# Four graph layers on eight cores: label masks before the Wd product, label counts on TensorE, and a new order of steps

## The chip, the cores and the metric

One Trainium2 chip, all eight of its NeuronCores. Each core works on its own four of the 32 samples and never speaks to another. The metric is the device time of the slowest core in microseconds. The engines are called PE (TensorE), DVE (VectorE), ACT (ScalarE), POOL (GpSimd) and SP (SyncE, which here only issues DMAs); PEld is PE's weight load.

## The reference, cut to what matters

The input is `x` (32 x 256 x 256) and a 0/1 adjacency `adj` (32 x 256 x 256, int32). Four layers follow one another on each sample:

```python
x = L0(x, adj, adj)   # layer norm, 8-head masked attention with an edge bias, MLP with gelu
x = L1(x, adj)        # 8-head masked attention, layer norm
x = L2(x, adj)        # one-head masked attention with D = 256, layer norm
x = L3(adj, adj, x)   # aggregation by label, gated update, layer norm
```

L2, after the scores: `w = softmax(sc)`, `out = w @ V`, `y = x + out @ Wo + bo`, layer norm. L3 is the layer that the change is mostly about:

```python
labels = jnp.arange(1, 5)
mask = (adj[None] == labels[:, None, None, None]).astype(dt)
weight = mask / (jnp.sum(mask, axis=-1, keepdims=True) + 1e-8)
agg = jnp.einsum('dbmn,bnh->bmdh', weight, hid).reshape(B, N, 4 * H)
out = jax.nn.relu(agg @ Wd.T + bd)
r = sigmoid(out @ Wri.T + bri + hid @ Wrh.T + brh)
z = sigmoid(out @ Wzi.T + bzi + hid @ Wzh.T + bzh)
n = tanh(out @ Wni.T + bni + r * (hid @ Wnh.T + bnh))
out = layernorm((1 - z) * n + z * hid)
```

All four labels are worked through, whatever values `adj` holds.

## The kernel before

A core holds two samples at a time (s = 0, 1) and does two rounds. A step is a name with its sample and indices, as `("agg", 0, 2)`. The list `STEPS` (line 78) gives one order of all steps of a core; `walk` (line 431) goes through it once per engine, and each engine executes the part of each step that it has a function for. So the list fixes by hand the order of instructions on every engine and of the DMAs on SP, and it interleaves the attention of one sample with the last layers of the other. Handoffs are semaphores: `wait(sem, key)` waits for as many increments as steps of that name have been passed, `after(sem, step)` for those up to one given step. A wait blocks everything that stands later on the same engine.

Matrices are kept in two parts: a high one, rounded to `fp32r`, and a low one, the remainder. A product of two such matrices is three matmuls per 128 x 128 block (high-high, high-low, low-high), made by `products` (line 1241: lines 1245, 1247 and, after the low part is there, 1252). The ACT copy that makes most high parts is line 753, the transposes are matmuls with the identity.

The late layers run for a sample in these steps:

- `turn`, `turn_low`: four transposes of the layer's rows (line 1347); ACT copies the bank to the high part, DVE makes the low part (line 1030).
- `a2`, `score2`, `turn_p2`: scores of layer two, their softmax without its division, and the transpose of the probabilities.
- `z2` (line 1497): four fp32 products of 128 x 256, each two matmuls in the trace (line 1503), with the features in the partitions. ACT makes the high part, DVE (`z2_low`, line 1146) the low. `proj(s, "vo2")` multiplies by the folded V and O matrix; DVE divides by the softmax sum while it adds the residual (line 1093, two instructions). Layer norm follows: `stats`, `centre`, `norm`.
- `turn_adj` (line 1519), `masks` (line 1153): the adjacency is transposed and compared with 1 to 4, four masks.
- `count` (line 1159): on DVE, eight compare-and-add instructions over the rows of `adjf` (line 1164), then epsilon and reciprocal; it stands in the early part of a round.
- `wd(s, d)` for each of four labels: `hid @ Wd_d` in banks 6 and 7, 12 matmuls; ACT rounds it (line 753, `hh`), `wd_low` (line 1112) makes the low part. `agg(s, d)`: 8 matmuls with the mask as the stationary operand (line 1546); DVE scales by the reciprocal count, one per partition, and sums in `y` (lines 1182, 1186).
- `turn_out` (line 1556): four transposes of the sum; `relu` on ACT reads them (line 856), POOL rounds (line 661), DVE takes the low part (line 1100). `gates_hid`, `gates_out`, `gates`, `cand`, `turn_back` and the last layer norm follow.

In the second round of s = 1 (`t.far`) the late steps use banks 0 to 3 and the places of early weights, so that both samples' last layers can overlap. The weights come through a ring of two buffers in the tile `rc`; POOL splits each into high and low (lines 595, 598).

On SP, `load_adj(s, 1)` waits for `turn_adj` and `count`, `load_x(s, 1)` for `turn` and `residual`. At the start SP issues adjacency, columns, x, layer-norm rows and the weights q, k, v; PE runs 22 warming transposes (line 1297) before the first turn.

Of the kernel before, what the change touches and what calls it, by code (L numbers as in the profile page):

```python
# [55 lines left out]
for _n in DRAM:  # L56
# [25 lines left out]
    ("first_low", "q0"), ("turn", 0, "in"), ("load_second",), ("first", "v0"), ("first_low", "k0"),  # L82
    ("turn_low", 0, "in"), ("prep_mask", 0), ("first_low", "v0"), ("qk", 0, 0), ("load_adj", 1, 0), ("count", 0),
    ("qk_low", 0, 0), ("second",), ("pair", 0, 0, 0), ("score", 0, 0, 0), ("score", 0, 0, 1), ("stats", 1, "in"),
    ("centre", 1, "in"), ("split", "w1", 3), ("load_ring",), ("split", "w2", 1), ("residual", 0, "in"), ("v", 0, 0),
    ("pair", 0, 0, 1), ("turn_p", 0, 0, 0), ("score", 0, 0, 2), ("norm", 1, "in"), ("turn_p", 0, 0, 1),
    ("score", 0, 0, 3), ("turn", 1, "in"), ("pair", 0, 0, 2), ("turn_low", 1, "in"), ("turn_p", 0, 0, 2),
    ("split", "w1", 1), ("score", 0, 0, 4), ("qk", 1, 0), ("score", 0, 0, 5), ("pair", 0, 0, 3), ("qk_low", 1, 0),
    ("turn_p", 0, 0, 3), ("score", 0, 0, 6), ("prep_copy", 1), ("score", 0, 0, 7), ("pv", 0, 0, 3), ("prep_bias", 1),
    ("turn_p", 0, 0, 4), ("v", 1, 0), ("split", "w2", 0), ("turn_p", 0, 0, 6), ("split", "w1", 2), ("recip_turn", 0, 0),  # L90
    ("turn_p", 0, 0, 5), ("pair", 1, 0, 0), ("prep_zero", 0), ("recip", 0, 0), ("prep_edge", 1), ("turn_p", 0, 0, 7),
    ("prep_mask", 1), ("score", 1, 0, 0), ("score", 1, 0, 1), ("pv", 0, 0, 7), ("heads", 0, 0), ("split", "w2", 2),
    ("split", "w1", 0), ("heads_low", 0, 0), ("pair", 1, 0, 1), ("turn_p", 1, 0, 0), ("score", 1, 0, 3),
    ("score", 1, 0, 2), ("proj", 0, "o0"), ("turn_p", 1, 0, 1), ("pair", 1, 0, 2), ("split", "q1", 0),
    ("turn_p", 1, 0, 2), ("stats", 0, "mid"), ("turn_p", 1, 0, 3), ("split", "w2", 3), ("residual", 0, "mid"),
    ("centre", 0, "mid"), ("norm", 0, "mid"), ("turn", 0, "norm"), ("score", 1, 0, 4), ("turn_low", 0, "norm"),
    ("score", 1, 0, 5), ("count", 1), ("pv", 1, 0, 3), ("up", 0, 0), ("pair", 1, 0, 3), ("split", "k1", 0),
    ("up", 0, 1), ("up", 0, 2), ("up", 0, 3), ("up_low", 0, 0), ("down", 0, 0), ("score", 1, 0, 6), ("down", 0, 1),
# [1549 lines left out]
```

## Time and profile before

| | us |
|---|---|
| median of 3 runs | 384.13 (383.67 to 385.95) |
| the profiled execution | 383.91 |
| its span, first to last instruction of the slowest core | 381.8 |
| spans of its eight cores | 374.1 to 381.8 |

The page describes one execution on core 5. Times in rows count from the span's start. A matmul's busy time includes its pipelined end, so several in a row overlap.

### The profile page before, as it was taken

Reading aid. Unit: us, or ns where it says so; the run is one execution under the profiler, and the core shown is the slowest. Engines: PE = TensorE matmul, PEld = TensorE weight load, DVE = VectorE, ACT = ScalarE, POOL = GpSimd, SP = SyncE. Lnnn points to the kernel's source line nnn. Section 1 sums busy time; section 2 is a strip of 40 time slices with the busy share of each in tenths; the row PEclk is TensorE's granted clock in tenths of the full one; section 3 lists DMA queues with packets and bytes.
Section 4 is the critical chain, followed back from the end, with each engine's and each line's share of the span. In section 5 each row is a group of like instructions: output and inputs, shape, how many; then the busy total and the mean of one; then the engine's idle time right before and its main releaser. Section 6 shows DMA issues by size and latency. Waiting matters only on the chain. (4 is left out here: it accounts for less than half of the span.)

```text
span 381.8 us, 7341 instructions; the slowest of 8 cores (374.1 to 381.8 us)
## 1 busy us (share of the span) xinstructions
PE 329.6 (86%) x2670; PEld 289.8 (76%) x2670; DVE 254.3 (67%) x768; ACT 208.2 (55%) x538; POOL 138.7 (36%) x164
## 2 busy tenths in 40 slices
PE   5678879898997788999789998997999987998981
PEld 4557648887995668988669986996987667998980
DVE  3985588457547578767779859548355858675745
ACT  1366756666765463344645358666796872414330
POOL 2329873600366616635100473500230121104251
PEclk9598987999999899996999999999799998999996
DMA  6920110113022211001000000000000000000001
GB/s 167 321 94 27 58 51 15 47 29 109 3 58 82 58 55 29 2 0 30 28 2 0 30 0 2 29 2 2 0 3 2 0 2 1 3 2 0 2 0 55
DMA packets 7763, 13.32 MB, mean 35 GB/s; under 512 B 816, under 2 KB 3888, under 8 KB 7600
## 3 DMA queue, kind: packets, MB, share of 16 engines
q1 hardware_dynamic: 7728, 12.87, 11.3%
q8 instruction: 21, 0.34, 0.3%
q14 instruction: 14, 0.11, 0.1%
HBM read 11.81 MB, written 1.05 MB: 34 GB/s over the span
## 5 line engine op out<-in xcount | busy, mean ns | idle before, releaser
L783 ACT ACTIVATE S<-S,nmax 128x256 f32<-128x256 f32 x128 | 63.6, 499 | 14.4 <-DVE nmax L1051 13.9
L604 POOL TENSOR_TENSOR rstd<-rstd,power 128x2 f32<-128x2 f32 x20 | 16.2, 808 | 137.3 <-DVE rstd L996 137.3
L1051 DVE CUSTOM_DVE_ANT_0 S<-bank,nb 128x256 f32<-128x256 f32 x128 | 47.6, 419 | 12.2 <-PE bank L1382 12.0
L1245 PE MATMUL bank<-tTh,WH 128*128 128x256 f32 x176 | 50.8, 315 | 3.6 <-DVE WL L915 3.1
L1395 PE MATMUL bank<-ident,S 128*128 128x128 f32 x256 | 42.2, 286 | 8.4 <-ACT PT L753 6.3
L753 ACT ACTIVATE PT<-bank 128x512 f32<-128x512 f32 x64 | 37.7, 589 | 20.6 <-PE bank L1395 18.6
L1247 PE MATMUL bank<-tTh,WL 128*128 128x256 f32 x176 | 48.4, 302 | 0.0
L1245 PEld LDWEIGHTS bank<-tTh,WH 128*128 128x128 f32 x176 | 36.9, 210 | 7.1 <-issue 5.1
L1395 PEld LDWEIGHTS bank<-ident,S 128*128 128x128 f32 x256 | 29.2, 143 | 16.8 <-ACT PT L753 9.9
L1247 PEld LDWEIGHTS bank<-tTh,WL 128*128 128x128 f32 x176 | 37.0, 210 | 0.0
L1245 PE MATMUL bank<-WH,tTh 128*128 128x256 f32 x120 | 32.6, 303 | 2.1 <-ACT tTh L753 1.9
L661 POOL TENSOR_SCALAR hh<-hf 128x512 fp32r<-128x512 f32 x19 | 12.2, 641 | 54.8 <-ACT hf L803 25.4
L1247 PE MATMUL bank<-WL,tTh 128*128 128x256 f32 x120 | 30.8, 288 | 0.0
L1252 PE MATMUL bank<-tTl,WH 128*128 128x256 f32 x176 | 30.2, 296 | 0.0
L1100 DVE TENSOR_TENSOR hl<-hf,hh 128x512 fp32r<-128x512 f32 x19 | 15.4, 816 | 18.8 <-POOL hh L661 18.8
L1245 PEld LDWEIGHTS bank<-WH,tTh 128*128 128x128 f32 x120 | 23.3, 194 | 4.9 <-issue 2.1
L1252 PEld LDWEIGHTS bank<-tTl,WH 128*128 128x128 f32 x176 | 26.3, 205 | 0.0
L1382 PE MATMUL bank<-kh,qh 32*128 32x256 f32 x128 | 22.1, 341 | 4.5 <-DVE kl L1039 3.1
L1347 PE MATMUL bank<-ident,nx 128*128 128x128 f32 x64 | 14.0, 328 | 12.0 <-DVE nx L1023 11.9
L598 POOL TENSOR_TENSOR WL<-rc,WH 128x512 fp32r<-128x512 f32 x18 | 23.8, 1320 | 1.5
L783 ACT ACTIVATION_READ_ACCUMULATOR S<-S,nmax 128x1 f32 x128 | 24.2, 189 | 0.0
L1247 PEld LDWEIGHTS bank<-WL,tTh 128*128 128x128 f32 x120 | 23.5, 196 | 0.0
(235 smaller groups left out, 871.7 us busy)
## 6 DMA issues: line engine op xcount, KB each, us to landing
rc<-weights SPq DMA_DIRECT2D x22, 256.0 KB, 2.7
rowv<-rows SPq DMA_DIRECT2D x1, 1536.0 KB, 12.4
adjb<-adj SPq DMA_DIRECT2D x4, 256.0 KB, 2.9
xin<-x SPq DMA_DIRECT2D x4, 256.0 KB, 4.1
out<-res_y SPq DMA_DIRECT2D x4, 256.0 KB, 2.2
S<-weights SPq DMA_DIRECT2D x3, 256.0 KB, 7.7
hf<-weights SPq DMA_DIRECT2D x1, 512.0 KB, 12.6
res_y<-weights SPq DMA_DIRECT2D x1, 512.0 KB, 14.2
```

Of the source, the lines that this page charges most:

```text
L598: e.tensor_tensor(lo, part, f32(hi), ALU.subtract).then_inc(split_lo, 1)
L604: e.tensor_tensor(rstd[:, s, :], rstd[:, s, :], power[:, :], ALU.pow).then_inc(rstd_ok, 1)
L753: e.activation(dst, src, ACT.Copy).then_inc(done, 1)
L783: e.activation(S[:, h % SLOTS, r, :], S[:, h % SLOTS, r, :], ACT.Exp, bias=nmax[:, h % SLOTS, r:r + 1], scale=-1.0, accum_out=rsum[:, r, h ...
L1051: e.tensor_tensor_reduce(S[:, h % SLOTS, r, :], halved(h % 2)[:, r, :], nbias[s][a][:, r, :], 1.0, 3.3e38, ALU.add, ALU.min, nmax[:, h % S ...
L1100: tt(half_lo(t)[:, slot, :], half_f(t)[:, slot, :], f32(half_hi(t)[:, slot, :]), ALU.subtract).then_inc(done, 1)
L1245: e.matmul(dst, lh, rh, start=first and n == 0, stop=False, skip_group_check=True)
L1247: e.matmul(dst, *other, start=False, stop=False, skip_group_check=True)
L1252: ins = e.matmul(dst, *low, start=False, stop=last and n == len(terms) - 1, skip_group_check=True)
L1347: ins = e.transpose(halved(bk(t, 4))[:, c, r * P:r * P + P], rows[:, s, r, c * P:c * P + P], ident[:, :])
L1382: ins = e.matmul(halved(one % 2)[:, r, :], left[p:p + HD, s, c, r * P:r * P + P], right[p:p + HD, s, c, :], start=n == 0, stop=n == 2)
L1395: ins = e.transpose(halved(2)[:, k, r * P:r * P + P], S[:, h % SLOTS, r, k * P:k * P + P], ident[:, :])
```

## The change

Layer two: `z2` produces rows (samples' nodes in the partitions) instead of features, DVE divides by the softmax sum there, the result is transposed by a `turn(s, "z2")`, and `proj(s, "vo2")` only adds the residual. Layer three: `hid` is split once (`hidden`: high on POOL, low on DVE); `agg(s, d)` multiplies it by the mask, which is now the moving operand, DVE scales by the reciprocal counts, which now lie along the free dimension, POOL makes the high part, `agg_low` the low one; `wd(s, d)` adds its products for all four labels in bank 4, features in the partitions, and `relu` reads that bank. `turn_out` is gone. `count` is 16 matmuls of a mask with two columns of ones; `count_low` makes the reciprocals and spreads each over 128 elements in the tiles `V` and `xin`, `spread` transposes these (8 transposes), ACT copies them to `rc` (far: `PT`), after the last weight split. `load_x(s, 1)` waits for `spread`; `load_adj(s, 1)` no longer waits for the counts. One small DVE instruction writes the columns of ones. The whole list of steps has another order.

```diff
 STEPS = [
-    ("first", "q0"), ("first", "k0"), ("load_adj", 0, 0), ("load_cols",), ("prep_copy", 0), ("load_x", 0, 0),
-    ("gains",), ("stats", 0, "in"), ("warm", 22), ("load_ln",), ("load_first", "q0"), ("load_first", "k0"),
-    ("prep_bias", 0), ("centre", 0, "in"), ("load_first", "v0"), ("load_x", 1, 0), ("norm", 0, "in"), ("prep_edge", 0),
...
+    ("load_x", 0, 0), ("stats", 0, "in"), ("load_ln",), ("first", "q0"), ("load_adj", 0, 0), ("centre", 0, "in"),
+    ("norm", 0, "in"), ("turn", 0, "in"), ("prep_copy", 0), ("load_first", "q0"), ("load_cols",), ("prep_bias", 0),
+    ("warm", 22), ("gains",), ("load_first", "k0"), ("first_low", "k0"), ("first_low", "q0"), ("prep_edge", 0),
+    ("load_first", "v0"), ("load_x", 1, 0), ("first_low", "v0"), ("load_adj", 1, 0), ("first", "k0"),
+    ("turn_low", 0, "in"), ("first", "v0"), ("prep_mask", 0), ("qk", 0, 0), ("stats", 1, "in"), ("split", "w1", 1),
...
+    ("norm", 1, "l2"), ("hidden", 1), ("turn_p", 0, 0, 7), ("turn", 1, "l2"), ("pv", 0, 0, 7), ("turn_low", 1, "l2"),
+    ("agg", 1, 0), ("agg", 1, 1), ("load_x", 1, 1), ("agg_low", 1, 0), ("stats", 1, "in"), ("gates_hid", 1, "r"),
+    ("prep_edge", 1), ("prep_bias", 1), ("wd", 1, 0), ("prep_zero", 0), ("agg_low", 1, 1), ("agg", 1, 2),
...
+    ("pv", 1, 1, 7), ("heads", 1, 1), ("heads_low", 1, 1), ("z2", 0),
+    ("proj", 1, "o1"), ("stats", 1, "l1"), ("turn", 0, "z2"), ("count", 0), ("turn_low", 0, "z2"), ("count_low", 0),
+    ("centre", 1, "l1"), ("norm", 1, "l1"), ("proj", 0, "vo2"), ("spread", 0, 1), ("residual", 1, "l1"),
+    ("turn", 1, "l1"), ("stats", 0, "l2"), ("spread", 0, 0), ("turn_low", 1, "l1"), ("centre", 0, "l2"),
+    ("turn_adj", 1), ("norm", 0, "l2"), ("a2", 1), ("hidden", 0), ("score2", 1), ("masks", 1), ("agg", 0, 0),
...
@@ SP
                     wait(res_ok, "residual", alone=True)
+                    wait(spread_mm, "spread", alone=True)
                 e.dma_start(xin[:, s, :, :], x_v[2 * ahead + s]).then_inc(x_in[s], 16)
@@ POOL
+            def hidden(s):
+                wait(norm_ok, "norm", 2, alone=True)
+                e.tensor_scalar(flat(hidh[s]), flat(nx[:, s, :, :]), 1.0, 0.0, ALU.mult, ALU.add).then_inc(hid_hi, 1)
+            def agg(s, d):
+                if d >= 2:
+                    after(wd_mm, ("wd", s, d - 2))
+                wait(agg_ok, "agg", alone=True)
+                high(d % 2, agg_hi)
@@ ACT
-            def z2(s):
-                wait(z2_mm, "z2")
-                copy(flat(tT_hi(t)[:, 0, :, :]), bank[:, bk(t, 4), :], z2_hi)
-            def wd(s, d):
+            def spread(s, p):
+                e.wait_ge(split_lo, len(SPLITS))
+                wait(spread_mm, "spread")
+                copy(flat(counts(t)[:, 2 * p:2 * p + 2, :]), bank[:, bk(t, 6 + p), :], spread_ok)
@@ DVE
-                if name == "vo2":
-                    wait(rec2_ok, "z2")
-                    for r in range(RT):
-                        op = stt(y[:, s, r, :], halved(bk(t, 5))[:, r, :], rec2[t.far][:, r:r + 1], res[:, s, r, :], ALU.mult, ALU.add)
...
+                for r in range(RT):
+                    tsc(y[:, s, r, :], halved(bk(t, 5))[:, r, :], rec2[t.far][:, r:r + 1], None, ALU.mult).then_inc(z2_ok, 1)
+            def count_low(s):
+                wait(cnt_mm, "count")
+                tsc(rcnt[t.far][:, :], bank[:, bk(t, 6), 0:LABELS * RT * CW:CW], AGG_EPS, None, ALU.add).then_inc(cnt_eps, 1)
+                wait(cnt_eps, "count")
+                e.reciprocal(rcnt[t.far][:, :], rcnt[t.far][:, :]).then_inc(rc_ok, 1)
+                wait(rc_ok, "count")
+                for p in range(2):
+                    some = rcnt[t.far][:, 2 * RT * p:2 * RT * (p + 1)]
+                    e.tensor_copy(rspread[s][p], some.unsqueeze(2).to_broadcast([P, 2 * RT, P])).then_inc(rcol_ok, 1)
             def agg(s, d):
...
+                tt(half_f(t)[:, d % 2, :].rearrange("p (c m) -> p c m", c=DC), halved(bk(t, 6 + d % 2)),
+                   counts(t)[:, d, :].unsqueeze(1).to_broadcast([P, DC, D]), ALU.mult).then_inc(agg_ok, 1)
@@ PE
+            def count(s):
+                wait(mask_ok, "masks", LABELS)
+                for l in range(LABELS):
+                    for r in range(RT):
+                        at = (l * RT + r) * CW
+                        for k in range(DC):
+                            ins = e.matmul(bank[:, bk(t, 6), at:at + CW], masks_of(t, s)[l][:, k, r * P:r * P + P], ones_r[:, :],
+                                           start=k == 0, stop=k == DC - 1)
+            def spread(s, p):
+                wait(rcol_ok, "count_low", 2, 1 - p)
+                for n in range(2 * RT):
+                    ins = e.transpose(bank[:, bk(t, 6 + p), n * P:n * P + P], rspread[s][p][:, n, :], ident[:, :])
+            def agg(s, d):
...
+                            ins = e.matmul(halved(bk(t, 6 + d % 2))[:, c, :], half[:, k, c * P:c * P + P], masks_of(t, s)[d][:, k, :],
             def wd(s, d):
...
+                terms = [(halved(bk(t, 4))[:, m, :], w2("wd", DC * d + c, m * P, P), (half_hi(t)[:, d % 2, c * D:c * D + D], half_lo(t)[:, d % 2, c * D:c * D + D]))
+                         for c in range(DC) for m in range(DC)]
+                ins = products(terms, "right", lambda: after(agg_lo, ("agg_low", s, d)), d == 0, d == LABELS - 1)
-            def turn_out(s):
```

## Rows read from the trace of the kernel before

**Rows 1.** The cores: span of each and its mean granted clock.
```profile
core 5: 381.8 us, clock 0.938
```

**Rows 2.** The page: busy time of the engines; the chain's shares by engine.
```profile
PE 329.6 (86%) x2670; PEld 289.8 (76%) x2670; DVE 254.3 (67%) x768; ACT 208.2 (55%) x538; POOL 138.7 (36%) x164
...
PE 26%; DVE 6%; issue 3%; POOL 2%; ACT 1%; POOLq 0%; DVEq 0%
```

**Rows 3.** Windows of the late layers: length, busy us of each engine, granted clock, DMA.
```profile
124.00:162.00 38.00, 32.21 (x253) 28.74 (x254) 27.63 (x79) 18.13 (x48) 20.18 (x23) 0.96 0.13 36
186.00:212.00 26.00, 22.84 (x193) 20.12 (x191) 21.18 (x69) 13.93 (x38) 1.65 (x2) 1.00 0.03 11
320.00:371.00 51.00, 49.02 (x380) 47.16 (x380) 32.16 (x74) 17.12 (x37) 13.77 (x15) 0.97 0.00 1
```

**Rows 4.** Timeline of PE: start, length of the merged run, instruction and count.
```profile
141.81 1.07 PE L1412 MATMUL bank<-PT,V 128*32 128x256 f32 x16
...
148.55 0.63 PE L1546 MATMUL bank<-hh,qh 128*128 128x256 f32 x4
...
363.98 0.60 PE L1556 MATMUL bank<-ident,res_y 128*128 128x128 f32 x4
```

**Rows 5.** Groups by line and shape, PE and PEld: busy us, mean ns.
```profile
L1556 PE MATMUL bank<-ident,res_y 128*128 128x128 f32 x16 | 2.5, 276 | 0.1
...
L1546 PE MATMUL bank<-hh,qh 128*128 128x256 f32 x12 | 1.9, 280 | 0.0
...
L1412 PEld LDWEIGHTS bank<-PT,V 128*32 128x32 f32 x256 | 7.1, 112 | 8.1 <-issue 4.0 <-ACT PT L753 0.9
...
L1503 PEld LDWEIGHTS bank<-hf,nx 128*128 128x128 f32 x24 | 4.3, 189 | 1.1 <-ACT hf L753 0.4
```

**Rows 6.** Groups by line and shape, DVE.
```profile
L1100 DVE TENSOR_TENSOR hl<-hf,hh 128x512 fp32r<-128x512 f32 x19 | 15.4, 816 | 18.8 <-POOL hh L661 18.8
L1164 DVE TENSOR_SCALAR_CACHE_REDUCE marks<-adjb 128x256 f32<-128x256 f32 x32 | 13.4, 419 | 1.0
...
L1186 DVE SCALAR_TENSOR_TENSOR res_y<-bank,rcnt,res_y 128x256 f32<-128x256 f32 x24 | 10.4, 476 | 1.7 <-PE bank L1546 1.5
...
L1112 DVE TENSOR_TENSOR hl<-bank,hh 128x512 fp32r<-128x512 f32 x12 | 8.2, 686 | 4.5 <-ACT hh L753 4.5
...
L1061 DVE COPY nx<-rec 128x512 f32<-128x512 f32 x8 | 5.2, 644 | 0.3
...
L1164 DVE DVE_READ_ACCUMULATOR marks<-adjb 128x1 f32 x32 | 2.6, 82 | 0.0
```

**Rows 7.** Groups by line and shape: ACT's rounding of `wd`, POOL's rounding.
```profile
L753 ACT ACTIVATE hh<-bank 128x512 fp32r<-128x512 f32 x12 | 7.1, 595 | 13.9 <-PE bank L1252 12.2 <-PE bank L1546 1.8
...
L661 POOL TENSOR_SCALAR hh<-hf 128x512 fp32r<-128x512 f32 x19 | 12.2, 641 | 54.8 <-ACT hf L803 25.4 <-ACT hf L856 17.0 <-PE bank L1252 10.8
```

**Rows 8.** The tile `xin`: time from issue to landing of its four loads.
```profile
DMA to landing us min/median/max: 2.7/4.1/8.8
```

**Rows 9.** Timeline of the first 22 us: start, length, engine, instruction, idle time before.
```profile
1.52 4.96 PE L1297 MATMUL bank<-ident 128*128 128x128 f32 x22 [1.52 <-POOL ident L577]
...
7.15 0.75 DVE L989 BATCH_NORM_STATS2 st<-xin 128x6 f32<-128x256 f32 x2 [1.98 <-DMA xin<-x]
...
10.16 1.35 ACT L721 ACTIVATE WH<-S 128x512 fp32r<-128x512 f32 x2 [7.94 <-DMA S<-weights]
...
12.02 2.35 DVE L915 SCALAR_TENSOR_TENSOR WL<-S,WH 128x512 fp32r<-128x512 f32 x2
...
20.88 0.88 DVE L1039 SCALAR_TENSOR_TENSOR kl<-bank,colv,kh 128x256 fp32r<-128x256 f32 x2 [0.55 <-ACT kh L770]
...
21.81 0.39 PE L1382 MATMUL bank<-kh,qh 32*128 32x256 f32 x2 [0.82 <-DVE kl L1039]
```

**Rows 10.** Windows at the start; columns as in rows 3.
```profile
6.50:10.00 3.50, 0.01 (x1) 0.01 (x1) 2.54 (x9) 0.00 (x0) 1.39 (x2) 0.99 0.96 278
...
14.50:18.90 4.40, 4.38 (x20) 4.40 (x21) 4.16 (x17) 0.84 (x2) 0.00 (x0) 0.50 0.97 314
```

More of the change, by code:

```diff
@@ L84 @@
[L84 to L98, printed above, removed]
@@ L124 @@
-    ("agg", 0, 1), ("wd", 0, 3), ("recip", 1, 1), ("wd_low", 0, 3), ("agg", 0, 2), ("turn_p", 1, 1, 4), ("agg", 0, 3),
-    ("recip_turn", 1, 1), ("norm", 0, "in"), ("turn_p", 1, 1, 7), ("turn_out", 0), ("relu", 0), ("gates_hid", 0, "r"),
-    ("turn", 0, "in"), ("gates_hid", 0, "zn"), ("turn_low", 0, "in"), ("relu_low", 0), ("count", 0), ("split", "zi", 0),
-    ("gates_out", 0), ("pv", 1, 1, 7), ("gates", 0), ("qk", 0, 0), ("turn_adj", 1), ("heads", 1, 1), ("qk_low", 0, 0),
-    ("heads_low", 1, 1), ("pair", 0, 0, 0), ("cand", 0), ("load_adj", 1, 1), ("score", 0, 0, 1), ("score", 0, 0, 0),
@@ new lines @@
+    ("score2", 0), ("prep_copy", 0), ("pair", 1, 1, 3), ("pv", 1, 1, 3), ("split", "zi", 0), ("turn_p2", 0),
+    ("keeps", 1), ("score", 1, 1, 7), ("score", 1, 1, 6), ("masks", 0), ("turn_p", 1, 1, 5), ("z2", 0), ("count", 0),
+    ("count_low", 0), ("turn", 0, "z2"), ("turn_low", 0, "z2"), ("prep_edge", 0), ("split", "ni", 0),
+    ("turn_p", 1, 1, 4), ("proj", 0, "vo2"), ("turn_p", 1, 1, 6), ("recip", 1, 1), ("stats", 0, "l2"),
+    ("turn_p", 1, 1, 7), ("pv", 1, 1, 7), ("centre", 0, "l2"), ("spread", 0, 1), ("spread", 0, 0), ("norm", 0, "l2"),
@@ new lines @@
+    ("agg", 0, 3), ("gates_hid", 0, "r"), ("agg_low", 0, 2), ("count_low", 1), ("proj", 1, "vo2"), ("stats", 1, "l2"),
+    ("wd", 0, 2), ("spread", 1, 0), ("spread", 1, 1), ("agg_low", 0, 3), ("gates_hid", 0, "zn"), ("wd", 0, 3),
+    ("centre", 1, "l2"), ("norm", 1, "l2"), ("hidden", 1), ("relu", 0), ("agg", 1, 0), ("turn", 1, "l2"),
+    ("turn_low", 1, "l2"), ("agg_low", 1, 0), ("relu_low", 0), ("agg", 1, 1), ("agg", 1, 2), ("agg_low", 1, 1),
+    ("wd", 1, 0), ("gates_out", 0), ("agg_low", 1, 2), ("gates", 0), ("agg", 1, 3), ("gates_hid", 1, "r"), ("wd", 1, 1),
@@ L183 @@
+    ("wd", 1, 2), ("cand", 0), ("wd", 1, 3), ("relu", 1), ("gates_hid", 1, "zn"), ("agg_low", 1, 3), ("turn_back", 0),
+    ("relu_low", 1), ("stats", 0, "fin"), ("gates_out", 1), ("gates", 1), ("centre", 0, "fin"), ("cand", 1),
+    ("norm", 0, "fin"), ("turn_back", 1), ("stats", 1, "fin"), ("centre", 1, "fin"), ("store", 0), ("norm", 1, "fin"),
+    ("store", 1),
 ]
-LATE = ["turn_adj", "a2", "score2", "masks", "turn_p2", "z2", "z2_low", "wd", "wd_low", "agg", "turn_out",
+LATE = ["turn_adj", "a2", "score2", "masks", "turn_p2", "count", "count_low", "z2", "spread", "hidden", "agg", "agg_low", "wd",
@@ L1106, in up_low, with agg_low @@
                 low(j % 2, up_lo)
[L1108 to L1112 removed]
+            def agg_low(s, d):
+                after(agg_hi, ("agg", s, d))
+                low(d % 2, agg_lo)
             def mlp_sum(s):
```

291 lines of the change are left out of this document (136 added, 155 removed), and 3 rows, old and new, of the table STEPS.

## The prediction

> **What bounds the kernel now.** I read the cores first. The profiled core is the slowest, 381.8 us at a granted clock of 0.938 [rows 1], while the fastest took 374.1 us: the slowest core sets the metric, and part of its time is spent with the granted clock at its lower level, 1.2 instead of 2.4 GHz. Second, the busy shares and the chain that ended last: PE 86%, DVE 67%, ACT 55%, POOL 36%, and PE is the largest part of the chain [rows 2]. A busy PE is not one at its peak, so the third view is the stages where the changed code runs. Its four instances on a core (two samples in each of two rounds) lie at 124 to 162 us, 186 to 212 us, and together at 320 to 371 us. PE is busy for 32.2 of 38, 22.8 of 26 and 49.0 of 51 us there; DVE for 27.6, 21.2 and 32.2 [rows 3]. In the last stage, then, PE has 2 us of idle time and DVE 19; in the two earlier ones PE has 5.8 and 3.2 us. What is added to PE at the end can hardly hide, and what DVE is spared there is worth little. After 371 us follows a tail of gates, layer norm and store that neither version changes.
>
> **The change on PE, per sample.** Counting instructions in the diff: the 48 products with Wd and the 32 with the masks stay, only in the other order. `turn_out` (4 transposes) goes; `turn(s, "z2")` (4) and `spread` (8) come, and `count` as 4 x 2 x 2 = 16 products of 2 columns. Net: 8 transposes and 16 narrow products more.
> A transpose: four in a row span 0.60 us and one lasts 0.276, so they start (0.60 - 0.27) / 3 = 0.11 us apart. A product with a mask: four span 0.63 us, one lasts 0.280, so 0.117 us apart, with 256 columns [rows 4, 5]. Eight transposes are 0.87 us.
> The trace has no product of 2 columns. From above: it does not cost more than the same stationary mask with 256 columns, 0.117 us. From below: the sixteen matmuls of P and V, which load only 32 columns each, span 1.07 us, (1.07 - 0.38) / 15 = 0.046 us apart [rows 4]. Which end is nearer depends on the load. A load of 128 columns lasts 189 ns and one of 32 columns 112 ns, both of them fp32 [rows 5]: 0.80 ns per column, or 0.103 us for 128, beside a fixed part that overlaps. Each of the 16 narrow products loads a different 128-column piece of a mask, so I take 0.11 us: 1.76 us per sample, and 0.7 to 1.9 as bounds.
> On this the Trainium skill has two rules on one page. "TensorE: Matmul & The Clock Gate", section "LDWEIGHTS (loading the stationary operand)", lets the load time follow the columns loaded, 107 ns for 128; the slope above agrees. The section "Back-to-back issue gap" lists an issue floor near 25 ns for 1 to 64 moving columns, by which the 16 would cost 0.4 us, and the total below would be 4 us less; no row here shows such a spacing with full loads.
> Sum on PE: 0.87 + 1.76 = 2.63 us per sample, 10.5 us in four (bounds 6.4 to 11).
>
> **How much of it is on the path.** In the last stage two samples bring 5.3 us; I let 1.0 go into the 2.0 us of idle time, so 4.3. In 186 to 212 us: 2.2 of 2.6, the idle time there being in short waits for other engines. In 124 to 162 us, with 5.8 us idle: half, 1.3. Together 7.8 us (0 to 11).
>
> **DVE, ACT and POOL, per sample.** DVE is spared 8 counting instructions (0.42 and an accumulator read of 0.08 that overlaps in part, so 0.46), 4 `wd_low` of 0.69, 8 `agg` of 0.48, `z2_low` of 0.69, and two `proj` of 0.48 [rows 6]: 3.7 + 2.8 + 3.8 + 0.7 + 1.0, with three small ones about 12.4 us. It gets 4 `agg` over 512 elements (0.69, as `wd_low`, which also takes one operand from the bank), 4 `agg_low` and `hidden` (0.69 to 0.82, with POOL beside it or not), 2 spreading copies of 0.64, 2 scalings of 0.48 in `z2`, a `turn_low` and a `proj` of 0.69 [rows 6]: 2.8 + 3.8 + 1.3 + 1.0 + 1.4, with three small ones 10.7 us. DVE: -1.7 us. ACT loses five copies of 0.60 and gains three: -1.2 us. POOL gains five roundings of 0.64 [rows 7]: +3.2 us, and it has 18 us free in the first stage and 37 in the last [rows 3]. This relief counts only where PE waited for DVE or ACT, in the first round: I take -0.9 us of the 5.8 us relieved there (0 to -5).
>
> **Chains.** `z2`: between the probabilities and the layer-two output come a reciprocal and two scalings (0.16 + 0.87 us), four transposes (0.6 with their latency), less 0.2 in `proj`: 1.4 us, with handoffs 1.6. In the new order each such step has PE work behind it (`proj(1,"o1")`, `count`, `spread`, `turn_adj`, `a2` of the other sample), so nothing is counted. `agg`: the last mask product was followed by two sums on DVE, transposes and relu; before it stood ACT 0.60 and DVE 0.69. Now it is followed by DVE 0.69, POOL 0.64, DVE 0.75, and the last four products; relu then reads the bank directly. That is about 0.7 us shorter and lies under `wd` of the earlier labels. `masks` to `agg` is new: 1.76 + 1.7 + 0.6 + 1.2 us on PE, DVE, PE, ACT, 5.2 us in all before the first weighting; the order puts `agg(s,0)` and `agg(s,1)`, 1.9 us, and other steps into it. Nothing, up to 1.6 us per sample.
>
> **Moved transfers.** `load_x(s,1)` now waits for `spread`, since `xin` holds half of the spread counts, and for the turn of layer two. On SP `load_adj(1,1)` and the stores are queued behind. A load of x takes 2.7 us at least [rows 8]; for s = 1 the step `stats(1,"in")` stands two steps later on DVE, with about 2.9 us of DVE work issued between. I take +0.5 us (0 to 3.2 for both). Afterwards `prep_edge`, `agg_low(1,1)` and their readers would be late.
>
> **The start.** Now x lands at 7.15 us, behind adjacency and columns; PE warms up until 6.5, rests, and runs `qk(0,0)` from 14.5 us at half clock, which began at 12.0 us with two low halves on DVE (2.35 us); the first pair comes at 21.8 us [rows 9, 10]. In the changed order x is issued first, and the 22 warming transposes (4.96 us) stand after the turn of x, so they fill the time until the weights are split. The weights land at 10.2 us either way, since the transfer engines are 0.96 busy from 6.5 to 10 us [rows 10]. On DVE then come two low halves (to 13.7 us), `prep_edge` and the third (to 15.5), `turn_low` (to 16.2); the last parts of `qk` follow at 16.2, 0.5 us for q and, at full clock, 1.4 for k; ACT's two halves of k and DVE's (0.88) with handoffs, 1.9 us together, end at 20.0. So -1.8 us. Bounds: -3.5 if the clock and x come earlier, +0.5 if `qk` is still at half clock.
>
> **Sum.** 7.8 - 0.9 + 0.5 - 1.8 = +5.6 us. The profiled execution took 383.9 us, 381.8 of it the span: 389.5. The median shown, 384.13, is 0.2 above that execution: 389.7 us, 1.5% slower. A measurement of this kernel can tell about 1% from no change, 3.8 us.
>
> **Rivals.**
> 1. The narrow products are cheap and the gaps take the rest. At 0.046 us the 64 products cost 4.1 us less; with the share on the path of 0.75, -3.1; if half a microsecond more goes into idle time at each of two stages, -1.0: 385.6 us. For it: PE's idle time in the first two stages, 9.0 us. Against it: the slope of the loads. The floor of the skill's second rule belongs to this case. Chance 0.22.
> 2. Faster: DVE paces the late stages, PE only looks full because a matmul's end is modelled. Then the 1.7 us of relief counts and the PE work does not. The place is the handoff to DVE after each group in `wd`, `agg`; with three samples' worth, -5.1, and the start: 383.9 - 5.1 - 1.8 + 0.5 = 377.5, with the 0.2 377.7 us. It decides as soon as DVE's idle time in the last stage is below PE's. Against it: 18.8 us idle on DVE, 2.0 on PE [rows 3]. Chance 0.10.
> 3. The longer handoffs show. If each sample's z2 chain and the way from `masks` to the weighting stand open by 1.6 us: 389.7 + 6.4 = 396.1 us. For it: each step passes PE, ACT, DVE, POOL in turn, and engines take their work strictly in the listed order. Against it: the fillers named. Chance 0.18.
>
> **How the numbers follow.** The forecast has 0.50, by itself 386 to 394. Slower by over 1% (above 388.0): 0.8 of the forecast's 0.50, a tenth of rival 1, nearly all of rival 3: 0.59. Faster by over 1% (under 380.3): rival 2 and a crumb of rival 1, 0.11. Within 1%: 0.30. The range 381 to 398 leaves out rival 2 and the end of rival 3.
>
> **What would show it.** Right: in 320 to 371 us, moved on by some 4 us, PE still above 95% busy; 64 products of 2 columns starting about 0.11 us apart; the first pair near 20 us; DVE in total 6 to 7 us less, ACT about 5 less, POOL 13 more; the tail after the last `gates_out` as long as now. Wrong: narrow products at 0.05 us or less (rival 1); PE with many waits on DVE or POOL in the last stage (rival 3); a last stage no longer than now in spite of the added instructions (rival 2). `stats(1,"in")` waiting over 1.5 us for x, or a first pair after 22 us, would break single terms.

## The result and the profile after

The changed kernel takes 1.0116 times as long as before, with a 95% interval of 1.0071 to 1.0162. The kernel is slower, by about 1%. Forecast: 389.7 against 384.13 us, a ratio of 1.0145, inside the interval. In part of the executions (seven of the twelve of the changed kernel) some cores ran at a lower granted clock, about 0.89 where the others had 0.96; the ratios leave such executions out, except that of a_cnt2, which had no other, and a_cnt32 and after_again, with one other each, have no ratio.

So a second measure is used below: "span per core" is the median span over all cores, in all executions of a kernel, whose granted clock was at least 0.91. By it before has 378.6 us and the changed kernel 382.5 us, +3.9 us. Where two such figures are compared with a ±, it is a 95% interval over executions.

The profiled execution took 386.8 us. Its cores:

```profile
core 4: 385.0 us, clock 0.950
...
die 0 (median of its cores): 382.5 us, clock 0.960
die 1 (median of its cores): 383.8 us, clock 0.957
```

The page, busy time of the engines and the engines' shares of the chain that ended last:

```profile
PE 336.8 (87%) x2766; PEld 297.9 (77%) x2766; DVE 254.5 (66%) x705; ACT 203.1 (53%) x530; POOL 153.3 (40%) x184
...
PE 19%; issue 12%; DVE 4%; POOL 3%; ACT 2%; POOLq 0%; DVEq 0%
```

Beside [rows 2]: 96 instructions more on PE, as counted (24 per sample); POOL +14.6 us and ACT -5.1 us, as forecast (13 and 5); DVE +0.2 us with 63 instructions fewer, where 6 to 7 us less were forecast. The granted clock of this slowest core is higher than in [rows 1], 0.950 against 0.938, so the clock's mean does not explain a longer time.

The late stages, in windows with the columns of [rows 3] (the slowest core again; the second and third stage are now longer):

```profile
124.00:162.00 38.00, 35.90 (x277) 31.86 (x276) 26.96 (x68) 13.04 (x36) 19.12 (x23) 0.90 0.11 29
...
186.00:225.00 39.00, 36.53 (x304) 32.87 (x300) 28.67 (x65) 14.92 (x39) 15.41 (x17) 1.00 0.05 15
...
320.00:374.00 54.00, 51.96 (x422) 50.24 (x421) 37.13 (x79) 14.86 (x33) 21.19 (x26) 1.00 0.00 1
372.00:385.00 13.00, 2.94 (x20) 2.33 (x18) 7.95 (x17) 1.75 (x4) 4.09 (x5) 0.71 0.12 40
```

In 124 to 162 us PE's idle time has gone from 5.8 to 2.1 us. Not all of that is added work: the granted clock in this window is 0.90 instead of 0.96, and at the lower level the same work keeps PE busy for longer. The last stage reaches to 374 us with PE 96% busy, and the tail behind it is as long as before (11.0 us after 374, 10.8 after 371 there).

Now one run of narrow products, in PE's timeline and by the products' own line, with min/median/max in ns:

```profile
318.21 0.58 PE L1543 MATMUL bank<-ones_r,qh 128*128 128x2 f32 x4
318.65 0.58 PE L1543 MATMUL bank<-ones_r,ql 128*128 128x2 f32 x4
```
```profile
L1543 PEld LDWEIGHTS bank<-ones_r,ql x16: 192/192/192, 135.5 to 332.4; 128*128 128x128 f32 x16
L1543 PE MATMUL bank<-ones_r,ql x16: 250/250/250, 135.6 to 332.4; 128*128 128x2 f32 x16
```

Four of them span 0.58 us and one lasts 0.250, so they start (0.58 - 0.25) / 3 = 0.11 us apart. The next four begin 0.44 us after the first four. Two columns are moved, and the piece costs as much as with 256 columns [rows 4]: what the two have in common is the load of 128 columns, 192 ns long and overlapped. The products that load 32 columns and move 256 start 0.046 us apart [rows 4]. So the spacing goes with the columns loaded.

The start, in the timeline (columns as in [rows 9]; brackets are idle time before, or the time of the releaser):

```profile
3.80 0.75 DVE L1009 BATCH_NORM_STATS2 st<-xin 128x6 f32<-128x256 f32 x2 [3.80 <-DMA xin<-x]
...
7.61 4.83 PE L1307 MATMUL bank<-ident 128*128 128x128 f32 x22
...
13.05 0.36 PE L1255 MATMUL bank<-tTh,WH 128*128 128x256 f32 x1 [0.60 <-DVE WL L935]
...
17.57 0.88 DVE L1059 SCALAR_TENSOR_TENSOR kl<-bank,colv,kh 128x256 fp32r<-128x256 f32 x2 [0.34 <-ACT kh L796]
18.50 0.39 PE L1395 MATMUL bank<-kh,qh 32*128 32x256 f32 x2 [0.98 <-DVE kl L1059]
```

x comes 3.4 us earlier, and the first pair starts at 18.5 us instead of 21.8.

For the whole path one can follow the steps that both kernels share. The start of the `pair` steps (products of q and k with 32 rows), median over the eight cores of the two profiled executions, in us:

```
                                 before   after   difference
round 0, first pair                21.2    18.2      -3.0
round 0, third pair                29.3    24.0      -5.3
round 0, layer 1, s=1, first      115.4   111.1      -4.4
round 1, layer 0, s=1, first      223.7   223.1      -0.7
round 1, layer 1, s=1, first      290.1   290.6      +0.5
round 1, last pair                299.3   303.3      +4.0
end                               379.4   382.6      +3.2
```

So the changed kernel is 4.4 us ahead when the late layers of the first round begin, loses 3.7 us across their two stages, 1.2 us more before 290 us, and 2.7 us from there to the end. (Some of the intervals are moved by reordering: the last pair stands in another place of the list.)

### The profile page after: what moved, and what is told of

It is laid out like the page before. It is cut to its first block and busy times, and to the rows that moved or that the text cites. A ratio compares the mean times of both kernels' runs of the same rounds, so it can differ in the third digit from the quotient of the medians.

```text
span 385.0 us, 7494 instructions; the slowest of 8 cores (380.1 to 385.0 us)
## 1 busy us (share of the span) xinstructions
PE 336.8 (87%) x2766; PEld 297.9 (77%) x2766; DVE 254.5 (66%) x705; ACT 203.1 (53%) x530; POOL 153.3 (40%) x184
## 5 line engine op out<-in xcount | busy, mean ns | idle before, releaser
L779 ACT ACTIVATE PT<-bank 128x512 f32<-128x512 f32 x66 | 39.1, 592 | 31.0 <-PE bank L1408 24.8
L1408 PE MATMUL bank<-ident,S 128*128 128x128 f32 x256 | 43.6, 294 | 8.4 <-ACT PT L779 7.2
L1113 DVE TENSOR_TENSOR hl<-hf,hh 128x512 fp32r<-128x512 f32 x31 | 26.5, 855 | 31.2 <-POOL hh L672 31.2
L672 POOL TENSOR_SCALAR hh<-hf 128x512 fp32r<-128x512 f32 x31 | 20.7, 668 | 64.7 <-PE bank L1262 21.0
L1408 PEld LDWEIGHTS bank<-ident,S 128*128 128x128 f32 x256 | 30.3, 148 | 16.1 <-ACT PT L779 12.5
L779 ACT ACTIVATE tTh<-bank 128x512 fp32r<-128x512 f32 x21 | 12.5, 594 | 23.3 <-PE bank L1360 23.2
L1360 PEld LDWEIGHTS bank<-ident,nx 128*128 128x128 f32 x64 | 7.4, 151 | 19.7 <-DVE nx L1043 12.9
L1255 PE MATMUL bank<-WH,tTh 128*128 128x256 f32 x72 | 19.9, 307 | 2.0 <-ACT tTh L779 1.2
L1255 PE MATMUL bank<-hh,WH 128*128 128x256 f32 x84 | 21.1, 285 | 0.3 <-POOL hh L672 0.3
```

What stands on the lines that cost most here:

```text
L672: e.tensor_scalar(half_hi(t)[:, slot, :], half_f(t)[:, slot, :], 1.0, 0.0, ALU.mult, ALU.add).then_inc(done, 1)
L779: e.activation(dst, src, ACT.Copy).then_inc(done, 1)
L1113: tt(half_lo(t)[:, slot, :], half_f(t)[:, slot, :], f32(half_hi(t)[:, slot, :]), ALU.subtract).then_inc(done, 1)
L1255: e.matmul(dst, lh, rh, start=first and n == 0, stop=False, skip_group_check=True)
L1360: ins = e.transpose(halved(bk(t, 4))[:, c, r * P:r * P + P], rows[:, s, r, c * P:c * P + P], ident[:, :])
L1408: ins = e.transpose(halved(2)[:, k, r * P:r * P + P], S[:, h % SLOTS, r, k * P:k * P + P], ident[:, :])
```

## The experiments

Kernels with a name in a_ start from the changed kernel, those in b_ from the kernel before. What the first ones had to tell apart: is it the added work on PE (my theory), or the longer handoffs, or neither?

**after_again**: the changed kernel once more, with no edit, on another chip, which the next three share.

> The changed kernel as it is, to have it on the same chip as the three beside it. Both theories: 1.007 to 1.016 times the kernel before, narrow products 0.112 us apart, first pair near 18.5 us.

Its lowest time was 388.7 us, beside a median of 384.97 for before (+1.0%). Span per core 382.2 us, against 382.5 in the first measurement. The level of the changed kernel is the same on another chip.

**a_cnt2**: one narrow product for each k instead of sixteen per sample; all eight counts take the first one's value, and seven are left out.

```diff
-                for l in range(LABELS):
-                    for r in range(RT):
+                for l in range(1):
+                    for r in range(1):
```

> The changed kernel without 14 of the 16 narrow products of each sample: only the count of label 1 in the first half of the rows is made, and all eight columns use it, so the counts are wrong. On PE 14 x 0.112 = 1.57 us less per sample, 6.3 us in four. Theory PE (added PE work lies on the path with a share near 0.7): 4.4 us less than the changed kernel, 1.2%, about as fast as the kernel before. Rival waits (the added work fills idle time, the loss comes from longer handoffs): under 1.5 us less, 0.4%.

Span per core 378.6 us, 3.8 ±1.2 less than the changed kernel and no more than before. (Its ratio, 1.0192 [1.0151, 1.0233], is the exception named in the result section and says nothing on this question.) Removed were 14 products per sample, 56 x 0.112 = 6.3 us of PE: 3.8 of it came back, 0.6. Taking the narrow products out gives back as much as the changed kernel lost in all. That is a net figure: b_pe below shows that the added work costs more, and that something else gains.

**a_cnt32**: each narrow product twice; the counts stay the same.

```diff
-                for l in range(LABELS):
+                for l in [n for n in range(LABELS) for _ in range(2)]:
```

> The changed kernel with each narrow product made twice: 16 x 0.112 = 1.79 us more PE work per sample, 7.2 us in four, nothing else. Theory PE: 5 us more than the changed kernel, 1.3%. Rival waits: under 2 us more.

Its lowest time was 399.4 us, span per core 395.4 us: +13 us for 64 x 0.112 = 7.2 us of products. That is more than the added work. The granted clock per core fell from 0.959 to 0.934, and the windows around two doubled runs show where (core 4; the columns are those of [rows 3]: after the length PE's busy time, and the granted clock third from the end):

```profile
132.00:136.00 4.00, 4.00 (x21) 3.70 (x21) 2.13 (x6) 1.19 (x2) 0.00 (x0) 0.54 0.00 0
...
331.00:337.00 6.00, 6.00 (x53) 5.95 (x52) 4.11 (x10) 2.08 (x6) 1.23 (x2) 1.00 0.00 0
337.00:341.00 4.00, 4.00 (x17) 3.53 (x17) 1.17 (x4) 0.00 (x0) 0.00 (x0) 0.57 0.00 0
```

From 331 to 337 us PE is busy all the time with 53 instructions and the clock is full; in the 4 us behind, the granted clock is 0.57, that is mostly 1.2 GHz, and PE is as busy with 17. Such a fall stands within 4 us behind 31 of the 32 doubled runs in the profiled execution (four runs on each of eight cores). So the narrow products may cost more than their spacing; this led to a_cnt256.

**a_z2old**: layer two's z2 and its projection as before the change (high and low halves straight from the bank, the division after the projection, no `turn` of z2).

```diff
-    ("count_low", 0), ("turn", 0, "z2"), ("turn_low", 0, "z2"), ("prep_edge", 0), ("split", "ni", 0),
+    ("count_low", 0), ("z2_hi", 0), ("z2_low", 0), ("prep_edge", 0), ("split", "ni", 0),
...
+                if name == "vo2":
+                    wait(rec2_ok, "z2")
+                    for r in range(RT):
+                        op = stt(y[:, s, r, :], halved(bk(t, 5))[:, r, :], rec2[t.far][:, r:r + 1], res[:, s, r, :], ALU.mult, ALU.add)
```

> The changed kernel with layer two's z2 as before: features in the partitions, no turn of z2, the division in proj. PE 4 transposes less per sample (0.44 us, 1.7 in four), the chain from probabilities to proj shorter by about 1.6 us. Theory PE: 1.2 to 2 us less than the changed kernel, 0.3 to 0.5%. Rival chains (the longer z2 chain stands open): up to 6 us less, 1.6%. If the chain is hidden and the PE work too: no difference.

Ratio 1.0087 [1.0031, 1.0143], span per core 381.8 us: 0.7 ±1.2 less than the changed kernel. Four transposes per sample (1.7 us in all) and the longer chain (1.6 us per sample, 6.4 in all, by rival 3) went, and next to nothing came back. Had the longer chain stood open, 6 us would have come back. The longer handoffs of z2 are hidden, as forecast; rival 3 loses this half of its case.

**a_cnt256**: the same count, but each product moves 256 columns of ones instead of 2.

```diff
-        ones_r = sb("ones_r", [P, CW], F32R)
+        ones_r = sb("ones_r", [P, 2, P], F32R)
...
-                            ins = e.matmul(bank[:, bk(t, 6), at:at + CW], masks_of(t, s)[l][:, k, r * P:r * P + P], ones_r[:, :],
+                            ins = e.matmul(bank[:, bk(t, 6), at:at + D], masks_of(t, s)[l][:, k, r * P:r * P + P], ones_r[:, :, :].rearrange("p a b -> p (a b)"),
```

> The changed kernel with 256 columns of ones in each narrow product instead of 2; the 14 or so columns that the next product does not overwrite hold the same counts. Queue theory (a narrow product costs its 0.112 us of queue time and nothing else): a product then starts 0.117 instead of 0.112 us after the last, 64 x 0.005 = 0.3 us longer. Clock theory (a run of 2-column products, the array nearly empty, is followed by a fall of the granted clock, as at 134 to 142 us in the changed kernel and not with 14 of 16 products gone): the fall at 134 to 142 us is gone, the mean clock of an undisturbed core rises from 0.959 to about 0.965 and the kernel is 1 to 2 us shorter, although it does more.

Ratio 1.0044 [0.9990, 1.0099], span per core 381.4 us at a clock of 0.965: moving 128 times as much, it is 1.1 ±0.8 us faster by the span (the intervals of the two ratios overlap). The products' price does not fall with fewer columns. What differs is the clock behind them. The windows on core 0 of the changed kernel, then of a_cnt256, around the first run of the products:

```profile
130.00:134.00 4.00, 3.41 (x27) 2.77 (x25) 2.85 (x11) 1.61 (x5) 0.00 (x0) 0.99 0.00 0
134.00:138.00 4.00, 3.58 (x16) 3.37 (x16) 1.89 (x5) 0.72 (x2) 0.00 (x0) 0.59 0.01 4
```
```profile
134.00:138.00 4.00, 3.66 (x32) 3.45 (x32) 2.07 (x7) 1.09 (x2) 0.00 (x0) 1.00 0.00 0
138.00:142.00 4.00, 2.63 (x30) 1.57 (x28) 3.66 (x12) 1.19 (x2) 0.88 (x1) 1.00 0.02 4
```

On five of the eight cores of the changed kernel the clock falls to 0.57 to 0.59 for some 4 us between 133 and 142 us although PE was busy before; on none in a_cnt256 or a_cnt2. What the fall costs can be read between two pairs that enclose it, the last before it and the next (near 127 and 168 us): 41.5 to 41.8 us on the five cores, 40.1 to 40.2 on the three others. But at the end the five have a median span of 382.7 us and the three of 382.5, for the three met the lower clock elsewhere, with means of 0.956 to 0.964. The 1.5 us are shown for this stretch, not for the end.

**b_pe**: the kernel before, with the 16 narrow products and 8 transposes added per sample and read by nothing. The narrow products take the mask's own first two columns; nothing else is changed.

```diff
+            def extra(s):
+                wait(mask_ok, "masks", LABELS)
+                for l in range(LABELS):
+                    for r in range(RT):
+                        for k in range(DC):
+                            e.matmul(bank[:, bk(t, 6), 2 * (l * RT + r):2 * (l * RT + r) + 2], masks_of(t, s)[l][:, k, r * P:r * P + P],
+                                     masks_of(t, s)[0][:, k, 0:2], start=k == 0, stop=k == DC - 1)
+                for n in range(8):
+                    e.transpose(bank[:, bk(t, 6), n % 4 * P:n % 4 * P + P], ident[:, :], ident[:, :])
```

> The kernel before with the changed kernel's extra PE work and nothing else: per sample 16 products of a mask with 2 columns and 8 transposes of the identity, none of which is read, behind z2_low (for the last sample behind gates_out of the other). 16 x 0.112 + 8 x 0.109 = 2.66 us per sample, 10.7 us in four. Theory PE (share near 0.6 to 0.75 on the path): 6.4 to 8 us more than the kernel before, 1.7 to 2.1%. Rival waits (the added work fills idle time, the change's loss is from its handoffs): under 2 us more, 0.5%.

Ratio 1.0261 [1.0200, 1.0321], span per core 388.7 us: +10.0 us (384.4 x 0.0261 gives the same), and the added work is 64 x 0.112 + 32 x 0.109 = 10.7 us. Its groups by line and shape:

```profile
L1513 PE MATMUL bank<-qh,ql 128*128 128x2 f32 x16 | 2.3, 250 | 0.0
...
L1516 PE MATMUL bank<-ident 128*128 128x128 f32 x32 | 4.4, 279 | 0.0
```

In the old order, then, about nine tenths of the work on PE end up in the time (10.0 ±1.2 of 10.7 us). It is not spread evenly. Against before, the pairs' starts stand at -0.8 us near 133 us, +0.7 near 172, -0.3 near 187, +6.2 near 202, +4.3 near 304, and the end at +9.7. The second sample's 2.7 us of work alone thus cost over 6 us; b_pe256 below shows why. And the changed kernel, with the same work on PE, gained about 6 us somewhere else.

**b_start**: the kernel before with the start in the changed order. The first 27 steps are those of the changed kernel; the low half of qk and the first pair follow at once, without the steps (most of them of s = 1) that the changed kernel puts between. The count of s = 0 stands behind the second score.

```diff
-    ("first", "q0"), ("first", "k0"), ("load_adj", 0, 0), ("load_cols",), ("prep_copy", 0), ("load_x", 0, 0),
...
+    ("load_x", 0, 0), ("stats", 0, "in"), ("load_ln",), ("first", "q0"), ("load_adj", 0, 0), ("centre", 0, "in"),
...
+    ("second",), ("pair", 0, 0, 0), ("score", 0, 0, 0), ("score", 0, 0, 1), ("count", 0), ("stats", 1, "in"),
```

> The kernel before with the first 31 steps in the changed kernel's order (x issued first, warming transposes behind the first turn), the counting instructions of sample 0 behind its first two scores, and all else as before. Start theory: the first pair comes at 18.5 to 19 us instead of 21.2, and what is won there stays: 2 to 3 us less than the kernel before, 0.5 to 0.8%. Rival (the win is lost again, since the attention steps behind it wait for something else): the first pair is early, the end is not, under 0.5 us.

Ratio 1.0016 [0.9985, 1.0046]; span per core 380.3 us, 1.7 more than before. The first pair comes at 18.0 us, 3.2 earlier, but the third at 29.8, 0.5 later than before. In DVE's timeline the eight counting instructions stand from the first of them to the reciprocal behind the last:

```profile
20.62 0.41 DVE L1164 TENSOR_SCALAR_CACHE_REDUCE marks<-adjb 128x256 f32<-128x256 f32 x1
...
24.52 0.20 DVE L1171 RECIPROCAL rcnt<-rcnt 128x8 f32<-128x8 f32 x1
```

They hold DVE for 4.1 us where it is what the scores wait for, and eat the 3.2 us won.

**a_acthigh**: the high part of `agg` rounded by ACT's copy instead of POOL.

```diff
-                wait(agg_ok, "agg", alone=True)
-                high(d % 2, agg_hi)
+                wait(agg_ok, "agg")
+                copy(half_hi(t)[:, d % 2, :], half_f(t)[:, d % 2, :], agg_hi)
```

> The changed kernel with the high part of each agg rounded on ACT instead of POOL. POOL loses 16 roundings of 0.64 us, ACT gets 16 copies of 0.60. Handoff theory (the way DVE, POOL, DVE of agg stands open, or POOL beside DVE stretches DVE's own work): 1 to 3 us less than the changed kernel. Theory PE (what bounds is PE's work): no difference beyond 0.5 us.

Ratio 1.0181 [1.0112, 1.0250], span per core 387.2 us: 4.8 us slower than the changed kernel, which neither theory had. ACT's and DVE's groups:

```profile
L770 ACT ACTIVATE hh<-hf 128x512 fp32r<-128x512 f32 x12 | 7.6, 632 | 23.9 <-DVE hf L1195 13.8 <-PE bank L1262 10.2
```
```profile
L1113 DVE TENSOR_TENSOR hl<-hf,hh 128x512 fp32r<-128x512 f32 x31 | 25.7, 829 | 31.2 <-POOL hh L672 28.7 <-ACT hh L770 2.5
L1113 DVE TENSOR_TENSOR WL<-S,WH 128x512 fp32r<-128x512 f32 x5 | 3.4, 690 | 6.4 <-POOL WH L672 3.5 <-ACT WH L770 2.8
```

DVE's subtraction is hardly shorter in the large group (829 instead of 855 ns), but in that of the last sample it falls from 1208 to 690 ns, and DVE in total from 254.5 to 248.8 us: the half of the handoff theory on POOL and DVE is borne out, only not in the time. ACT, which takes its steps in the listed order, stands 23.9 us before these twelve copies, for DVE's scaled sum and for the bank; the softmax and the copies behind wait with it. More stretches at half clock follow (about 301 to 306 and 334 to 340 us). That the waits make the 4.8 us is the likely reading, not a shown one: no further run took them apart.

**b_start_late**: as b_start, with the count of s = 0 behind the last score of its first layer.

```diff
-    ("turn_p", 0, 1, 4), ("down", 1, 2), ("score", 0, 1, 7), ("turn_p", 0, 1, 5), ("down", 1, 3), ("split", "wd", 0),
+    ("turn_p", 0, 1, 4), ("down", 1, 2), ("score", 0, 1, 7), ("count", 0), ("turn_p", 0, 1, 5), ("down", 1, 3), ("split", "wd", 0),
```

> The kernel before with the changed kernel's start, as b_start, but with the eight counts of sample 0 in the first round moved behind its last score of layer one, near 105 us. In b_start the counts held DVE from 20.6 to 24.7 us, and the third pair came no earlier than in the kernel before. Theory (the start's win is real and was paid back to the counts on DVE): the third pair comes at 25 to 27 us instead of 29.3, and an undisturbed core ends 2 to 3 us earlier than in the kernel before. Rival (the order of the attention steps behind the start takes it back whatever DVE does): under 0.5 us.

Ratio 1.0000 [0.9958, 1.0042]. Now the third pair keeps 3.4 us and at 99.5 us there are still 2.3. Then the counts come in DVE's timeline, and after them the lead is gone (-0.1 us at the pair near 120 us, +0.4 at the next):

```profile
103.49 0.41 DVE L1164 TENSOR_SCALAR_CACHE_REDUCE marks<-adjb 128x256 f32<-128x256 f32 x1
...
107.39 0.20 DVE L1171 RECIPROCAL rcnt<-rcnt 128x8 f32<-128x8 f32 x1
```

**b_start_cnt1 and b_cnt1**: b_start, and the kernel before, with one counting instruction per sample instead of eight (seven counts are left out, all take the first one's value).

```diff
-                for l in range(LABELS):
-                    for r in range(RT):
...
+                tsc(marks[:, :], adjf[s][:, 0, :], 1.0, 0.0, ALU.is_equal, ALU.add, accum_out=cnt1[s][:, :]).then_inc(cnt_ok, 1)
```

> b_start with one counting instruction instead of eight per sample; the seven other counts are left out and all use the first. DVE has 7 x 0.46 = 3.2 us less per sample. Theory: the start's win of about 3 us stays, and the relief in the later rounds adds 0 to 3: 3 to 6 us less than the kernel before. Rival: under 1 us.

> The kernel before, in its own order, with one counting instruction instead of eight per sample; the seven others are left out. It prices DVE's relief alone, 12.9 us of DVE work in four samples. Theory PE (DVE off the path, the first counts hidden beside qk at half clock): 0 to 1.5 us less. Rival DVE (DVE paces): 3 us less or more.

b_start_cnt1: 0.9935 [0.9899, 0.9970], span per core 376.6 us, -2.0 us. b_cnt1: 0.9993 [0.9960, 1.0026], 378.4 us, -0.2 us. The start alone brings nothing, the relief of DVE alone nothing, both together 2 to 2.5 us (both kernels leave seven counts out, so this prices the work and is no version to use). In b_start_cnt1 the lead is 3.2 us at the first pair, 1.4 to 2.0 up to 133 us and 2.6 at 221 us: it holds through both attention layers.

**b_pe256**: b_pe with the sixteen added products over all 256 columns of the first mask.

```diff
-                                     masks_of(t, s)[0][:, k, 0:2], start=k == 0, stop=k == DC - 1)
+                                     masks_of(t, s)[0][:, k, :], start=k == 0, stop=k == DC - 1)
```

> b_pe with 256 columns instead of 2 in each of the 16 added products. b_pe ended 9.9 us later on undisturbed cores than the kernel before, for 10.7 us of added PE work. Queue theory: 0.3 us more than b_pe. Clock theory (few columns, lower granted clock behind them): about 1 us less than b_pe.

Ratio 1.0284 [1.0225, 1.0343], span per core 388.4 us; to b_pe +0.1 ±1.6 us, and the same mean clock, 0.952. The price per product is again nearly independent of the columns. The interval is too wide to say whether the gain of about 1 us from the wide products repeats. The traces say more. The windows on core 0 behind the second sample's added work, of b_pe and then of b_pe256:

```profile
192.00:198.00 6.00, 6.00 (x29) 6.00 (x30) 0.06 (x1) 0.60 (x1) 0.00 (x0) 0.50 0.00 0
```
```profile
192.00:198.00 6.00, 5.22 (x55) 4.79 (x54) 1.71 (x6) 1.20 (x2) 0.00 (x0) 1.00 0.00 0
```

On six of the eight cores of b_pe the clock falls to its lower level in or behind this run of narrow products, on none of b_pe256; the pair behind starts 6.2 us later than in before in the one, 3.8 in the other. (On two further cores of b_pe, and on two of b_pe256, a fall lies just ahead of the run, and the kernel before has one there on core 1 with no such run.) So the fall occurs in the old order too. Over the profiled executions it stands behind 6 of the 32 runs in the changed kernel (five times the first run of a core, once the second), 6 of 32 in b_pe (always the second), 31 of 32 in a_cnt32, and behind none of the 64 runs of wide products. So a fall is far more frequent behind narrow products than behind wide ones; why it comes behind one run and not behind another is not shown.

## Why the prediction came out as it did, by its steps

**The price on PE: right.** 0.112 us apart, 0.11 taken; transposes 0.109. [rows 5] gave it: the load's duration by the columns loaded. By the Trainium skill, "TensorE: Matmul & The Clock Gate", section "LDWEIGHTS (loading the stationary operand)", 128 columns are 107 ns; the spacing in the trace agrees (112 ns; one load lasts 192 ns there and overlaps its neighbours). The section "Back-to-back issue gap" with its floor near 25 ns for few columns, on which rival 1 leaned, is not what holds where each product loads a new full stationary operand. a_cnt2 shows the other half: without these products the loss is gone.

**"How much of it is on the path", 7.8 of 10.5 us: too small, in two of three stages.** b_pe has it at 10.0 ±1.2 of 10.7 us, b_pe256 at 9.8 of some 11. By the pairs' starts, the first stage took 1.5 us in both (1.3 forecast): there about half of the added work was hidden, as forecast. The second took 3.7 us in b_pe256 and 6.5 in b_pe, where the clock fell (2.2 forecast): its short waits were no room, and the lower clock was in no term. From the last pair to the end it was 5.4 and 5.6 us (4.3 forecast), so the 1.0 us put into the last idle time was not there either. Between 237 and 290 us b_pe gave 1.8 us back. In the changed kernel the two first-round stages lose 3.7 us (1.3 + 2.2 - 0.9 and the transfer's share of 0.5, at most 3.1, forecast), the stretch from 223 to 290 us 1.2 (none forecast), and from there to the end it is 2.7 (4.3 forecast): less than b_pe in all.

**"DVE is spared 1.7 us per sample": failed.** DVE's total did not move (6 to 7 us less forecast, 0.2 more measured). POOL's five more roundings per sample run beside it, and DVE's instructions last longer. The groups by line and shape, DVE:

```profile
L1113 DVE TENSOR_TENSOR hl<-hf,hh 128x512 fp32r<-128x512 f32 x31 | 26.5, 855 | 31.2 <-POOL hh L672 31.2
...
L1043 DVE SCALAR_TENSOR_TENSOR nx<-nx,rstd,rowv 128x256 f32<-128x256 f32 x32 | 19.7, 655 | 1.4 <-POOL rstd L615 1.4
...
L1195 DVE TENSOR_TENSOR hf<-bank,rc 128x512 f32<-128x512 f32 x12 | 8.2, 686 | 2.1 <-PE bank L1571 1.9
...
L1113 DVE TENSOR_TENSOR WL<-S,WH 128x512 fp32r<-128x512 f32 x5 | 6.0, 1208 | 5.7 <-POOL WH L672 5.7
```

The subtraction went from 816 to 855 ns, and twelve of its 31 took the place of `wd_low` with 686 [rows 6], which read one operand from the bank; the product with one operand in the bank stayed at 686. Against that nearest row the same subtraction from SBUF costs DVE 0.17 us more each, and in the last sample's group (`WL<-S,WH`, one instruction of 691 ns before) 0.5 us more. Together the subtractions of line 1113 take 32.5 us, where the same line took 16.1 for 20 of them before: 16.4 us for 16 more, priced at 11 to 13. The scale of line 1043 went from 610 to 655 ns. That it is POOL's work beside them is shown for a part by a_acthigh: with those roundings on ACT, 3.4 of the 32.5 us and 1.9 of line 1043's 19.7 are gone. What the relief is worth, put at -0.9 us, it is worth at the start and not in the late stages (next step).

**The start, -1.8 us: mis-sized, and not a term by itself.** -3.0 at the first pair, from the earlier x and the warmer clock (first `qk` at full clock; at 0.50 in [rows 10]), inside the bounds given. b_start shows that this alone ends at nothing, because the eight counts stand in DVE's way, at 20 to 25 us or, in b_start_late, at 103 to 107. Only with seven of the eight gone does it hold, 2.0 us at the end (b_start_cnt1). The forecast had -1.8 for the start and -0.9 for the relief, -2.7 together; as a pair they measured -2.0 to -2.5, but alone the relief is zero (-0.2 us) and the start zero by the ratio, 1.7 us of loss by the span.

**The moved transfer, +0.5 us: zero.** In the second round no `stats` waits for x; the only idle time is that of the start:

```profile
L1009 DVE BATCH_NORM_STATS2 st<-xin 128x6 f32<-128x256 f32 x8 | 3.0, 416 | 3.8 <-DMA xin<-x 3.8
```

**The chains at nothing: right for z2** (a_z2old). The way from `masks` to the weighting was not tried alone.

**The sum.** +5.6 us forecast, by the spans per core +3.9 us, by the ratio 1.0116 x 384.1 - 384.1 = +4.5 us (2.7 to 6.2). It came out near because errors of both signs met, which is luck: PE's share was 2.2 us too small, the transfer 0.5 too large, and some 4 us of gain were in no term. What stays open is those 4 us: b_pe costs 10.0 us, the changed kernel with the same work on PE 3.9, and of the 6 between them b_start_cnt1 accounts for 2.0. At the pair near 115 us the changed kernel is 4.4 us ahead and b_start_cnt1 1.7, so up to 2.7 us may lie in the new order of the attention layers, though other steps stand ahead of that pair in the two lists. The shorter chain of `agg` and ACT's 5 us come into question too; none of these was tried alone. And there is the clock, which no term holds. The median granted clock per core is 0.944 in before, 0.952 in b_pe and 0.959 in the changed kernel. Counted as full-speed time lost, (1 - clock) x span, that is 21.2, 18.7 and 15.7 us: an estimate from these figures, and an upper one, since part of the slow stretches is idle time. By it the changed kernel loses up to 3.0 us less to the clock than b_pe, which may be half of the 6; no run separates it. One part is in the timeline: before runs its first `qk` at 0.50 [rows 10], the changed kernel at full clock. Rival 1 (cheap products) falls by the spacing of 0.112, rival 2 (DVE paces) by b_pe and by b_cnt1, where seven counts less per sample on DVE bring 0.2 us, and rival 3 (handoffs) for z2 by a_z2old.

Of the versions tried, none that computes everything beats the kernel before: b_start_late equals it.

## What to carry to other kernels

Price a matmul by the operand it loads, not by the columns it moves: a count made of sixteen products of two columns costs sixteen full loads, 1.8 us per sample, and most of it ends up on the path where PE is about 90% busy. How much a stage's idle time takes in can't be told from its size: here half of the added work in one stage, next to nothing in the two others. Add the bare work to the old kernel, unread, to measure its share on the path, and compare the granted clock behind it too. And weigh an earlier start together with whatever fills the engine that comes next: the start and the removed counts were worth nothing each and 2 us as a pair here.

## What the hardware showed that I had not expected

- The granted clock can fall behind a short run of products with few moving columns, although PE was 85 to 97% busy ahead of it: to 0.57 to 0.59 over 4 us on five of eight cores in the changed kernel, and in b_pe's second sample to 0.50 on core 0 for 6 us. With each run doubled it falls behind 31 of 32, and the kernel takes 13 us more for 7.2 us of work, at a median clock of 0.934 instead of 0.959. With 256 columns in each product it falls behind none of 64. In the stretch itself a fall costs 1.5 us (changed kernel) or some 2.4 us (b_pe against b_pe256); at the end of the kernel little or nothing of it is left, 1.1 ±0.8 and -0.1 ±1.6 us.
- DVE's subtraction of two SBUF operands, of which POOL rounds one, takes 855 ns in the mean in one group and 1208 in another, where the product with an operand in the bank takes 686. With POOL's part in it moved to ACT (a_acthigh) the first group is at 829 and the second at 690.
